# A graph network with routed experts on one core: source ranks summed on TensorE, expert layers transposed and in rolling order

## The chip, the cores and the metric

The kernel runs on one NeuronCore of a Trainium2 chip. The metric is device time in microseconds of one execution, taken as the median of several runs. Engines: TensorE (PE, with its weight loads PEld), VectorE (DVE), ScalarE (ACT), GpSimd (POOL), SyncE (SP). A row such as "L1197 PE" is line 1197 of the kernel.

## The reference

3125 nodes with 256 features, 53125 directed edges sorted by destination, each with 256 features. All is float32.

```python
h = layernorm(x)                                   # per node
raw = concat([h[idx], edge, h[idx] + edge, h[idx] * edge])   # per edge, 1024 wide
messages = raw @ W.T + b          # W_fwd with idx = src, W_back with idx = dst
agg = segment_mean(messages)      # forward to dst, backward to src
x = x + (layernorm(leaky_relu(agg) + h) * gamma + beta)
z = layernorm(x)
e = argmax(z @ router_w.T + router_b)              # one of 32 experts per node
x = x + relu(relu(z @ W1[e] + b1[e]) @ W2[e] + b2[e])        # 256 -> 64 -> 256
```

## The kernel before, in words

**Preparation (0 to 174 us).** The edges get a slot in a table ordered by source block (25 blocks of 128 nodes). VectorE compares all edges with a block (L712, into `member`), scans the hits into ranks (L648) and masks them (L655), five blocks at a time into the five parts of `rank`; GpSimd adds the masked ranks into `pos` (L429), and its count `pick_done` releases the next scan (L647). Then VectorE casts `pos` into the edge table (L742), takes the layer norm of x (statistics L683 and L686, normalising L693) and sums weights (L702). SP stores h (L286) and fills the experts' input table `rows_by_expert` with ones (L294). GpSimd clears the arena in three pieces: L431 when its adds are over, L433 when h has been stored, L437 when the edge slots are known and SP's 25 fills of the source table (L283, each waiting for the one before) have landed. VectorE goes on with the destination side (L708 to L803); a long operation of it there is L783. At the end TensorE transposes the summed weights (L1077), ScalarE copies them (L527), and the edge loop starts.

**Edge passes (174 to 1913 us).** 440 tiles of 128 edges by destination, then 440 by source: gather, product, one-hot matrix, two products on TensorE (L1089, L1090), addition into the arena.

**Node stage (1913 to 2142 us).** For 25 blocks: six transposes (L1103) twice and 12 products (L1110), leaky ReLU, two layer norms, router. SP loads h and x of each block (L369, L370); GpSimd adds beta to x (L496), and VectorE uses it at L941. Behind block 20 of them SP's queue holds the experts' weights (L355 to L361): per half of the experts two loads of w1, one of w2, one of b2, one of b1.

**Expert stage.** The nodes are sorted by expert into 56 tiles of 128 rows: VectorE works out the slots (up to L994), GpSimd scatters 25 blocks (L502). Then 14 turns of ES = 4 tiles, each step for four tiles before the next step: load (L383, one transfer of 128 KB per tile), two transposes to bring features onto partitions (L1168), copy on ScalarE (L599), bias product and two first-layer products of 64 columns (L1181, L1184), ReLU (L604), transpose of the hidden rows (L1192) and copy (L1023), second layer of 256 columns with the bias as a 65th row (L1197), ReLU on VectorE into `y2` (L1028), store from ScalarE's queue (L609). The transposes of the next turn are issued before the second layer of this one. The order is that of the loops, written by hand; each engine reads its tiles' weight offsets into registers once per four tiles (L1173).

**Output.** GpSimd gathers each block's result (L512) into one of four slots, VectorE adds x (L1038), SP stores (L387), and a gather waits until the store four blocks earlier has landed:

```python
if b >= 4:
    g.wait_ge(out_done[b % 4], 16 * (b // 4))
g.indirect_dma_start(out=yg[0:n, b % 4, :], ...
```

Of the kernel before, what the change touches and what calls it, by code (L numbers as in the profile page):

```python
# [5 lines left out]
ALU = mybir.AluOpType  # L6
ACT = mybir.ActivationFunctionType
# [23 lines left out]
B1_AT = W_AT + 2 * W_LEN  # L31
# [8 lines left out]
def gnn_ffn(nc, x, src, dst, edge, w_fwd, b_fwd, w_back, b_back, gamma, beta,  # L40
            router_w, router_b, w1, b1, w2, b2, out):
    assert RP * RC == E and FT % ES == 0 and B1_AT + 2 * NH <= SB and NX // 2 <= NBLK
    assert NBLK % RANKS == 0
    ctx = ExitStack()
    with ctx:
# [92 lines left out]
        def sm(i, cols=2 * NBLK, dt=F32):  # L138
# [28 lines left out]
        xt2, xT2, y2 = (X[:, i * ES * D:(i + 1) * ES * D].rearrange("p (s w) -> p s w", s=ES) for i in range(3))  # L167
        h2 = X[:, 12 * D:12 * D + ES * NH].rearrange("p (s w) -> p s w", s=ES)
        hT2 = X[:, 13 * D:13 * D + ES * P].rearrange("p (s w) -> p s w", s=ES)
        yg = xT2  # L170
# [8 lines left out]
        h_ready, h_out = sem("h_ready"), sem("h_out")  # L179
# [7 lines left out]
        pick_done = [sem(f"pick_done{d}") for d in range(2)]  # L187
# [36 lines left out]
        xt_in = [sem(f"xt_in{s}") for s in range(ES)]  # L224

        f_xT, f_xTc, f_h, f_hc, f_hT, f_hTc, f_o, f_oc = (
            sem(n) for n in ("f_xT", "f_xTc", "f_h", "f_hc", "f_hT", "f_hTc", "f_o", "f_oc"))
        ys_out = [sem(f"ys_out{s}") for s in range(ES)]
        tiles_known = sem("tiles_known")
        ones_row = sem("ones_row")  # L230
        y_in = [sem(f"y_in{s}") for s in range(4)]
        out_ready = sem("out_ready")
        out_done = [sem(f"out_done{s}") for s in range(4)]


        f_h_ps = [ps[s][:, 512:512 + NH] for s in range(ES)]
        f_hT_ps = [ps[s][0:NH, 512 + NH:512 + NH + P] for s in range(ES)]
        f_o_ps = [ps[s][:, 512 + NH + P:512 + NH + P + D] for s in range(ES)]
        tot_ps = [ps[d][:, 0:NBLK] for d in range(2)]
        base_ps = [ps[d][:, 512:512 + NBLK] for d in range(2)]  # L240
        dis_ps = ps[2][:, 512:513]
        blk_ps = [ps[3][:, 512:512 + TILES], ps[3][:, 0:TILES]]
# [12 lines left out]
        def _(sp):  # L255
# [23 lines left out]
            with sp.Fori(0, NBLK) as b:  # L279
# [5 lines left out]
            sp.wait_ge(h_ready, 1)  # L285
            sp.dma_start(h_dram.rearrange("(b p) d -> p b d", p=P),  # L286
                         h_sb.rearrange("p (b d) -> p b d", b=NBLK)).then_inc(h_out, 16)

# [4 lines left out]
            for c in range(D // P):  # L293
                sp.dma_start(xs_dram[:, c * P:(c + 1) * P].rearrange("(a p) w -> p a w", p=P),  # L294
                             ones_m[:, :].rearrange("p (a w) -> p a w", a=1).broadcast_to([P, FT, P])).then_inc(xs_init, 16)
# [49 lines left out]
            def weights():  # L345
# [5 lines left out]
                b1_v = b1.rearrange("(a c e) n -> a c e n", a=1, e=2)  # L351
                for e in range(2):
                    at_e = W_AT + e * W_LEN
                    for k in range(2):
# [5 lines left out]
                    sp.dma_start(S[0:1, 0:NX // 2, B1_AT + e * NH:B1_AT + (e + 1) * NH],  # L360
                                 b1_v[:, :, e, :]).then_inc(ffw_in, 16)  # L361


# [16 lines left out]
            with sp.Fori(0, FT // ES) as k:  # L380
                for s in range(ES):
                    sp.wait_ge(f_xT, ES * k + s + 1)
                    sp.dma_start(xt2[:, s, :], xs_dram[bass.ds((ES * k + s) * P, P), :]).then_inc(xt_in[s], 16)  # L383
            for b in range(NBLK):
                n = P if b < NBLK - 1 else TAIL
                sp.wait_ge(out_ready, b + 1)
                sp.dma_start(out[b * P:b * P + n, :], yg[0:n, b % 4, :]).then_inc(out_done[b % 4], 16)  # L387
            for s in range(4):
                sp.wait_ge(out_done[s], 16 * len(range(s, NBLK, 4)))

        @block.gpsimd
        def _(g):
# [29 lines left out]

            po = pos[0:RP, :]
            g.memset(po, 0.0).then_inc(pick_done[FROM], RANKS)
            with g.Fori(0, NBLK - RANKS + 1, RANKS) as b0:
                for j in range(RANKS):
                    g.wait_ge(masked[FROM], b0 + (j + 1))
                    g.wait_ge(pick_done[FROM], b0 + (j + RANKS))
                    g.tensor_tensor(po, po, rank[0:RP, j * RC:(j + 1) * RC], ALU.add).then_inc(pick_done[FROM], 1)  # L429
# [76 lines left out]
            for s in range(ES):  # L506
                g.wait_ge(ys_out[s], 16 * (FT // ES))
            for b in range(NBLK):
                n = P if b < NBLK - 1 else TAIL
                if b >= 4:  # L510
                    g.wait_ge(out_done[b % 4], 16 * (b // 4))
                g.indirect_dma_start(  # L512
                    out=yg[0:n, b % 4, :], out_offset=None, in_=ys_dram[:, :],
                    in_offset=bass.IndirectOffsetOnAxis(ap=slot_xi[0:n, b:b + 1], axis=0)).then_inc(y_in[b % 4], 16)

        @block.scalar
        def _(a):
# [5 lines left out]
            a.activation(sm(1, NBLK), sm(0, NBLK), ACT.Sqrt).then_inc(std_ready, 1)  # L523

# [71 lines left out]
            def rows_back(k):  # L596
                for s in range(ES):
                    a.wait_ge(f_xT, ES * (k + 1) + s + 1)
                    a.activation(xT2[:, s, :], ps[s][:, 0:2 * P], ACT.Copy).then_inc(f_xTc, 1)  # L599

            def hidden(k):
# [627 lines left out]
```

## Time and profile before

| | before |
|---|---|
| median of 3 runs | 2401.17 us (2398.81 to 2403.19) |
| profiled execution | 2403.32 us, its span 2401.5 us |
| TensorE busy | 1680.9 us (70%) |
| VectorE busy | 1585.9 us (66%) |
| GpSimd busy | 1435.0 us (60%) |
| ScalarE busy | 1126.9 us (47%) |

The span runs from the first to the last record of the profiled execution. Shares of busy time are averages over stages with different limits; so a change in one stage is read from that stage's rows. Matmul spans are modelled and overlap, so distances between starts say more than the durations. An indirect transfer shows on GpSimd, a plain one on the queue of the engine that issues it (SPq, ACTq). "[5.06 <-DVE PROH L836]" is the engine's idle time before the instruction and what ended it.

### The profile page before, as it was taken

The page shows a single profiled execution, that of the slowest core. Times are in us where ns is not written, and L with a number is a line of the kernel's source. Part 1 is how long each engine was busy: PE and PEld are TensorE (multiplying, and loading weights), DVE is VectorE, ACT ScalarE, POOL GpSimd, SP SyncE. Part 2 cuts the span into 40 slices and gives each one's busy share as a digit, 9 for nine tenths or more (in the row PEclk, how much of TensorE's full clock was granted, in tenths as well). Part 3 has the DMA queues.
Part 4 walks back from the last instruction along what each step waited for, and adds up shares of the span by engine and source line. Part 5 has one row for each costly group of instructions (what it writes and reads, how often), then busy time and mean ns, then how long its engine had stood idle before and what let it go on. Part 6 is the DMA issues. An engine that isn't in the chain of part 4 may idle for free.

```text
span 2401.5 us, 39779 instructions
## 1 busy us (share of the span) xinstructions
PE 1680.9 (70%) x5236; PEld 1006.5 (42%) x5237; DVE 1585.9 (66%) x3357; ACT 1126.9 (47%) x3350; POOL 1435.0 (60%) x1446
## 2 busy tenths in 40 slices
PE   0016666666666666666666999999999798853991
PEld 0013333333333333333333555555555487742881
DVE  8875656555555565555555899999999767761222
ACT  0017656666666666566665455555555343310210
POOL 4447777777777777777777777777777410004004
PEclk9998888889888888888888999999999999975665
DMA  5255555555555555555554677666766611502334
GB/s 192 79 170 158 152 151 153 153 151 152 153 152 153 152 151 153 152 151 154 151 156 113 189 201 198 204 197 202 204 197 203 138 36 31 101 8 80 105 96 124
DMA packets 322972, 349.05 MB, mean 145 GB/s; under 512 B 112687, under 2 KB 279183, under 8 KB 322701
## 3 DMA queue, kind: packets, MB, share of 16 engines
q1 hardware_dynamic: 248746, 164.85, 25.8%
q0 software_dynamic: 66144, 176.68, 24.6%
q10 hardware_dynamic: 8064, 7.34, 0.9%
q14 instruction: 14, 0.11, 0.0%
q8 instruction: 4, 0.07, 0.0%
HBM read 260.25 MB, written 91.71 MB: 147 GB/s over the span
## 4 chain that ended last, share of the span: by engine, by line
PE 30%; issue 23%; POOL 21%; DMA 13%; DVE 10%; DVEq 1%; POOLq 1%; SPq 1%; ACT 0%; ACTq 0%
PE ps L1089 14%; POOL X L454 12%; POOL rows_by_src L463 8%; PE ps L1090 7%; DMA rows_by_src<-X,slot_to 5%; DMA X<-to_table 4%; PE ps L1184 2%; DMA X<-h_rows,X 2%; PE ps L1197 1%; PE ps L1181 1%; PE ps L1110 1%; PE ps L1168 1%; POOL rows_by_expert L502 1%; DVE arena L648 1%; DMA X<-outputs_by_expert,rows 1%
## 5 line engine op out<-in xcount | busy, mean ns | idle before, releaser
L1089 PE MATMUL ps<-X,PROH 128*128 128x512 f32 x1760 | 1019.7, 663 | 415.5 <-DVE PROH L836 414.7
L454 POOL DMA_INDIRECT X<-h_rows,X x880 | 846.9, 962 | 322.3 <-issue 219.4
L851 DVE TENSOR_TENSOR arena<-arena,ps 128x769 f32 x880 | 835.1, 949 | 29.9 <-PE ps L1090 28.6
L836 DVE TENSOR_TENSOR PROH<-X 128x256 f32<-128x256 f32 x880 | 376.9, 428 | 441.7 <-DMA X<-h_rows,X 328.9
L535 ACT ACTIVATE PROH<-dist,ones_m 128x128 f32<-128x128 f32 x880 | 353.4, 402 | 610.6 <-PE ps L1090 578.5
L1089 PEld LDWEIGHTS ps<-X,PROH 128*128 128x128 f32 x1760 | 344.6, 209 | 554.0 <-DVE PROH L836 507.8
L1090 PEld LDWEIGHTS ps<-PROH 128*128 128x128 f32 x1760 | 360.5, 205 | 479.0 <-issue 479.0
L1090 PE MATMUL ps<-PROH 128*128 128x257 f32 x1760 | 561.2, 402 | 0.0
L463 POOL DMA_INDIRECT rows_by_src<-X,slot_to x440 | 446.4, 1015 | 134.1 <-issue 130.5
L532 ACT ACTIVATE dist<-iota_f,key_blk 128x128 f32<-128x128 f32 x440 | 176.6, 401 | 14.3
L532 ACT ACTIVATE dist<-iota_f,X 128x128 f32<-128x128 f32 x440 | 170.6, 388 | 11.3 <-DMA X<-rows_by_src 11.3
L550 ACT ACTIVATE key_blk<-key_dst,first_n 128x1 f32<-128x1 f32 x440 | 129.6, 295 | 53.9
L1110 PE MATMUL ps<-w_gnn,X 128*128 128x256 f32 x600 | 140.5, 384 | 0.0
L547 ACT ACTIVATE key_dst<-late,X 128x1 f32<-128x1 f32 x440 | 129.6, 295 | 14.4
L496 POOL TENSOR_TENSOR arena<-arena,X 128x256 f32 x25 | 17.9, 716 | 194.7 <-DMA arena<-in_x_dram 194.7
L544 ACT ACTIVATE late<-X,first_e 128x1 f32<-128x1 int32 x440 | 123.9, 282 | 16.8 <-DMA X<-to_table 10.4
L512 POOL DMA_INDIRECT X<-outputs_by_expert,rows x25 | 24.3, 972 | 173.3 <-DMA outputs_by_expert<-X 159.7
L1110 PEld LDWEIGHTS ps<-w_gnn,X 128*128 128x128 f32 x600 | 110.6, 191 | 13.7 <-DVE X L896 0.5
L1054 PE MATMUL ps<-small,ones_m 125*128 125x25 f32 x4 | 1.2, 392 | 129.6 <-DVE arena L712 129.6
L1023 DVE COPY X<-ps 64x128 f32<-64x128 f32 x56 | 12.9, 283 | 111.9 <-PE ps L1192 111.9
L1168 PE MATMUL ps<-ident,X 128*128 128x128 f32 x112 | 27.1, 421 | 52.8 <-DMA X<-rows_by_expert 52.8
L429 POOL TENSOR_TENSOR arena<-arena 125x425 f32<-125x425 f32 x25 | 37.5, 1501 | 41.5 <-DVE arena L655 39.9
(189 smaller groups left out, 1098.6 us busy)
## 6 DMA issues: line engine op xcount, KB each, us to landing
X<-rows_by_src SPq DMA_DIRECT2D x440, 129.0 KB, 2.4
X<-in_edge_attr_dram SPq DMA_DIRECT2D x440, 128.0 KB, 2.5
X<-h_rows,X POOLq DMA_INDIRECT x880, 3.2
rows_by_expert<-ones_m SPq DMA_DIRECT2D x2, 3584.0 KB, 31.9
X<-rows_by_expert SPq DMA_DIRECT2D x56, 128.0 KB, 2.3
outputs_by_expert<-X ACTq DMA_DIRECT2D x56, 128.0 KB, 1.7
X<-to_table SPq DMA_DIRECT2D x440, 3.0 KB, 2.8
rows_by_src<-X,slot_to POOLq DMA_INDIRECT x440, 2.9
```

What stands on the lines that cost most here:

```text
L454: g.indirect_dma_start(out=Xv[:, u, at_:at_ + D], out_offset=None, in_=table_rows[:, :], in_offset=bass.IndirectOffsetOnAxis(ap=Xi[:, u, 2 ...
L463: g.indirect_dma_start(out=from_dram[:, :], out_offset=bass.IndirectOffsetOnAxis(ap=slot_to[:, u:u + 1], axis=0), in_=Xv[:, u, D:D + SENT] ...
L532: a.activation(dist[:, (u % 2) * P:(u % 2 + 1) * P], iota_f[:, :], ACT.Square, bias=key).then_inc(dist_ready, 1)
L535: a.activation(OHv[:, u % RING, :], dist[:, (u % 2) * P:(u % 2 + 1) * P], ACT.Relu, scale=-1.0, bias=ones_m[:, 0:1]).then_inc(oh_ready, 1)
L544: a.activation(late[:, w:w + 1], Xi[:, u, 2 * D + EDGE:2 * D + EDGE + 1], ACT.Relu, scale=-1.0, bias=first_e[:, bass.ds(n, 1)]).then_inc(l ...
L547: a.activation(key_dst[:, w:w + 1], late[:, w:w + 1], ACT.Identity, scale=4096.0, bias=Xv[:, u, 2 * D + NDST:2 * D + NDST + 1]).then_inc(k ...
L550: a.activation(key_blk[:, u:u + 1], key_dst[:, w:w + 1], ACT.Identity, bias=first_n[:, bass.ds(n, 1)]).then_inc(key_done, 1)
L836: v.tensor_tensor(PRv[:, u % RING, 0:D], Xv[:, u, 0:D], Xv[:, u, D:2 * D], ALU.mult).then_inc(prod_ready, 1)
L851: v.tensor_tensor(sums, sums, ps[u % RING][:, 0:SW], ALU.add).then_inc(summed, 1)
L1089: nc.tensor.matmul(acc[:, 0:512], OHv[:, u % RING, :], Xv[:, u, 0:2 * D], start=True, stop=True)
L1090: nc.tensor.matmul(acc[:, 512:SW], OHv[:, u % RING, :], PRv[:, u % RING, :], start=True, stop=True).then_inc(mm_done, 1)
L1110: last = nc.tensor.matmul(ps[2][:, 0:D], ST[:, d, kk, :], w_gnn[:, (d * 6 + kk) * D:(d * 6 + kk + 1) * D], start=(d == 0 and kk == 0), sto ...
```

## The change

Six edits:

1. The sum of the masked source ranks moves from GpSimd to TensorE: 25 products with the identity accumulate in PSUM, and `rank_summed` releases the scans. Both loops are written out.
2. The layer norm's statistics move ahead of the ranks; the normalising moves from VectorE to ScalarE (scale and shift), and h's store and the two fills of `rows_by_expert` from SP's queue to ScalarE's.
3. b1 is loaded transposed, hidden units on partitions, in one transfer instead of two.
4. The first expert layer is computed transposed: the weights are the stationary operand, after a copy to a fixed place by VectorE, and the bias goes into ScalarE's ReLU. The bias product, the transpose of the hidden rows and its copy are gone.
5. Tiles run in rolling order: transposes two tiles ahead, first layer one ahead. Each tile has a product with the identity whose result is overwritten (`keep_awake`), and six such products run once after the twentieth scatter. Loads and stores are one transfer of 512 KB per four tiles, both on SP's queue; `y2` holds four tiles. All 56 tiles are written out.
6. The output has eight slots instead of four (`YG`).

```diff
@@ VectorE, ranks; GpSimd's loop of 25 adds and its memset of pos are removed @@
-                        v.wait_ge(pick_done[FROM], b + 1)
+                        if b >= RANKS:
+                            v.wait_ge(rank_summed, b - RANKS + 1)
...
@@ VectorE @@
                 if d == FROM:
+                    statistics()
                     ranks_by_src()
-                    done(v.tensor_copy(mt[0:RP, :, SLOT], pos[0:RP, :]))
-                    normalise_and_sum_weights()
+                    done(v.tensor_copy(mt[0:RP, :, SLOT], pos_ps))
+                    sum_weights()
@@ TensorE @@
+                if d == FROM:
+                    for b in range(NBLK):
+                        j = b % RANKS
+                        pe.wait_ge(masked[FROM], b + 1)
+                        nc.tensor.matmul(pos_ps, ident[0:RP, 0:RP], rank[0:RP, j * RC:(j + 1) * RC],
+                                         start=b == 0, stop=b == NBLK - 1).then_inc(rank_summed, 1)
@@ ScalarE @@
+            a.wait_ge(shift_ready, 1)
+            for b in range(NBLK):
+                a.activation(h_sb[:, b * D:(b + 1) * D], x_sb[:, b * D:(b + 1) * D], ACT.Identity,
+                             scale=sm(0, NBLK)[:, b:b + 1], bias=sm(2, NBLK)[:, b:b + 1]).then_inc(h_rows, 1)
+            a.wait_ge(h_rows, NBLK)
+            a.dma_start(h_dram ...).then_inc(h_out, 16)
+            for c in range(D // P):
+                a.dma_start(xs_dram ...).then_inc(xs_init, 16)
@@ SP, weights @@
+                sp.dma_start(b1T, b1.rearrange("e h -> h e"), allow_slow_non_contiguous=True).then_inc(ffw_in, 16)
@@ SP, expert stage @@
+            def load_rows(k):
+                if k >= 2:
+                    sp.wait_ge(f_xT, ES * (k - 1))
+                sp.dma_start(xt2[k % 2], xs_dram[k * ES * P:(k + 1) * ES * P, :] ...).then_inc(xt_in[k % 2], 16)
+            load_rows(0)
+            load_rows(1)
+            for k in range(GROUPS_X):
+                if k + 2 < GROUPS_X:
+                    load_rows(k + 2)
+                sp.wait_ge(f_oc, ES * (k + 1))
+                sp.dma_start(ys_dram[k * ES * P:(k + 1) * ES * P, :] ..., y2).then_inc(ys_out, 16)
@@ GpSimd @@
+                if b == NBLK - 6:
+                    g.nop().then_inc(most_sent, 1)
@@ ScalarE, per tile: copy of transposes (rows_back), ReLU with bias (hidden) @@
+                a.activation(hT2[0:NH, t % ES, :], f_hT_ps[t % 2], ACT.Relu, bias=b1T[:, bass.ds(e, 1)]).then_inc(f_hTc, 1)
@@ VectorE @@
+            def results(t):
+                if t % ES == 0 and t:
+                    v.wait_ge(ys_out, 16 * (t // ES))
+                v.wait_ge(f_o, t + 1)
+                v.tensor_scalar(y2[:, t % ES, :], f_o_ps[t % 3], 0.0, None, ALU.max).then_inc(f_oc, 1)
+            for t in range(FT + 2):
+                if t < FT:
...
+                    first_weights(t, at_[2 * (t % ES)])
+                if t >= 2:
+                    results(t - 2)
@@ TensorE @@
+            def layer_1(t):
+                pe.wait_ge(f_w1, t + 1)
+                pe.wait_ge(f_xTc, t + 1)
+                if t >= 2:
+                    pe.wait_ge(f_hTc, t - 1)
+                for kk in range(2):
+                    last = nc.tensor.matmul(f_hT_ps[t % 2], w1s[:, t % ES, kk * NH:(kk + 1) * NH],
+                                            xT2[:, t % ES, kk * P:(kk + 1) * P], start=(kk == 0), stop=(kk == 1))
+                last.then_inc(f_h, 1)
+            def keep_awake(t):
+                if t >= 3:
+                    pe.wait_ge(f_oc, t - 2)
+                nc.tensor.matmul(f_o_ps[t % 3], ident[:, :], arena[:, 0:D], start=True, stop=True)
+            pe.wait_ge(most_sent, 1)
+            for i in range(6):
+                nc.tensor.matmul(f_o_ps[i % 3], ident[:, :], arena[:, 0:D], start=True, stop=True)
...
+            for t in range(FT):
...
+                if t + 2 < FT:
+                    rows_T(t + 2)
+                if t + 1 < FT:
+                    layer_1(t + 1)
+                keep_awake(t)
+                layer_2(t, at_[2 * (t % ES)])
```

## Rows read from the trace of the kernel before

**Rows 1.** Windows by stage: length, busy us (instructions) per engine, clock, DMA share, GB/s

```profile
1913.00:2142.00 229.00, 190.24 (x1052) 165.53 (x1052) 160.91 (x481) 80.70 (x149) 17.91 (x25) 0.95 0.22 49
2198.70:2353.30 154.60, 149.44 (x616) 124.16 (x616) 36.27 (x112) 30.10 (x112) 0.00 (x0) 0.61 0.31 95
```

**Rows 2.** Chain of waits in the expert stage: start us, us, what

```profile
2211.58 1.66 PE ps L1168 x8
2213.25 1.73 PE ps L1197 x8
...
2218.77 0.61 PE ps L1181 x2
2219.39 1.04 PE ps L1184 x4
```

**Rows 3.** Timeline of the tail, GpSimd's gathers: start us, us, what

```profile
2355.36 0.96 POOL L512 DMA_INDIRECT X<-outputs_by_expert,rows  x1 [0.30 <-issue]
...
2390.40 1.57 POOL L512 DMA_INDIRECT X<-outputs_by_expert,rows  x1 [1.42 <-DMA out_dram<-X]
```

**Rows 4.** Timeline of the preparation, VectorE and GpSimd

```profile
8.58 1.33 DVE L708 TENSOR_SCALAR arena<-arena 125x425 int32<-125x425 int32 x1 [7.09 <-POOL before L418]
9.18 0.49 POOL L424 MEMSET arena<- 125x425 f32 x1
...
29.62 5.08 DVE L648 TENSOR_TENSOR_SCAN arena<-arena,small 125x425 f32<-125x425 f32 x5 [0.26 <-issue]
...
57.70 2.61 DVE L655 TENSOR_TENSOR arena<-arena 125x425 f32<-125x425 f32 x5
...
88.60 4.09 POOL L431 MEMSET arena<- 128x4797 f32 x1
88.69 4.39 DVE L742 CAST arena<-arena 125x425 int32<-125x425 f32 x1 [5.32 <-POOL arena L429]
...
123.22 10.77 POOL L433 MEMSET arena<- 128x12800 f32 x1 [30.52 <-DMA h_rows<-arena]
...
130.64 3.73 DVE L722 TENSOR_SCALAR arena<-arena 125x425 f32<-125x425 int32 x1
...
140.93 12.25 POOL L437 MEMSET arena<- 128x14587 f32 x1 [6.95 <-DVEq L768]
140.96 0.21 DVE L771 TENSOR_TENSOR_SCAN small<-ones_m,ps 128x25 f32<-128x25 f32 x1 [1.66 <-issue]
```

**Rows 5.** Timeline of the preparation, TensorE: two products of 440 columns

```profile
154.31 3.29 PE L1063 MATMUL ps<-arena,ones_m 24*128 24x440 f32 x4 [15.38 <-DVEq L786]
```

**Rows 6.** Timeline of the first edge pass, TensorE after a long gap

```profile
615.91 2.07 PE L1089 MATMUL ps<-X,PROH 128*128 128x512 f32 x2 [5.06 <-DVE PROH L836]
```

**Rows 7.** Groups by line, 0 to 174 us: count, busy us, mean ns, idle before

```profile
L693 DVE TENSOR_SCALAR arena<-arena,small 128x256 f32<-128x256 f32 x25 | 8.2, 403 | 0.0
```

**Rows 8.** DMA issues of the page: queue, count, KB each, median us to landing

```profile
outputs_by_expert<-X ACTq DMA_DIRECT2D x56, 128.0 KB, 1.7
...
h_rows<-arena SPq DMA_DIRECT2D x1, 3200.0 KB, 10.9
```

**Rows 9.** Line L355 (loads of w1), then timelines of GpSimd and VectorE

```profile
DMA to landing us min/median/max: 4.6/8.1/11.2
...
2093.51 0.72 POOL L496 TENSOR_TENSOR arena<-arena,X 128x256 f32 x1 [21.86 <-DMA arena<-in_x_dram]
...
2096.66 0.48 DVE L941 SCALAR_TENSOR_TENSOR arena<-X,small,arena 128x256 f32 x1 [0.35 <-DVE X L938]
```

**Rows 10.** Timeline of the node stage, TensorE: 12 product records, six transposes

```profile
1938.87 2.76 PE L1110 MATMUL ps<-w_gnn,X 128*128 128x256 f32 x12
1941.47 0.82 PE L1103 MATMUL ps<-ident,PROH 128*128 128x128 f32 x6
```

**Rows 11.** Line L1028's durations; line L1181, idle before it, us and times

```profile
L1028 DVE TENSOR_SCALAR X<-ps x56: 415/424/425, 2213.7 to 2351.1; 128x256 f32<-128x256 f32 x56
...
  issue: 6.4, 14
```

More of the change, by code:

```diff
@@ L30 @@
 W_LEN = 2 * NH + D
-B1_AT = W_AT + 2 * W_LEN
+GROUPS_X = FT // ES
+YG = 8
 NONE = -1048576.0
@@ L165, in gnn_ffn @@
         R3 = w_gnn[0:1, 0:FT * (NX - 1)]
[L167 to L170, printed above, removed]
+        xt2 = [X[:, i * ES * D:(i + 1) * ES * D].rearrange("p (s w) -> p s w", s=ES) for i in range(2)]
+        xT2, y2 = (X[:, i * ES * D:(i + 1) * ES * D].rearrange("p (s w) -> p s w", s=ES) for i in (2, 3))
+        w1s = PROH[:, 0:ES * P].rearrange("p (s w) -> p s w", s=ES)
+        hT2 = PROH[:, ES * P:2 * ES * P].rearrange("p (s w) -> p s w", s=ES)
+        yg = X[:, 0:YG * D].rearrange("p (s w) -> p s w", s=YG)
+        b1T = rows[0:NH, 360:360 + NX]
         ps = [ctx.enter_context(nc.psum_tensor(f"ps{i}", [P, 1024], F32)) for i in range(4)]
@@ L186, in gnn_ffn @@
         masked = [sem(f"masked{d}") for d in range(2)]
-        pick_done = [sem(f"pick_done{d}") for d in range(2)]
+        pick_done = {TO: sem("pick_done")}
         slots_ready = sem("slots_ready")
@@ L386, in _ @@
                 sp.wait_ge(out_ready, b + 1)
-                sp.dma_start(out[b * P:b * P + n, :], yg[0:n, b % 4, :]).then_inc(out_done[b % 4], 16)
-            for s in range(4):
-                sp.wait_ge(out_done[s], 16 * len(range(s, NBLK, 4)))
+                sp.dma_start(out[b * P:b * P + n, :], yg[0:n, b % YG, :]).then_inc(out_done[b % YG], 16)
+            for s in range(YG):
+                sp.wait_ge(out_done[s], 16 * len(range(s, NBLK, YG)))
         @block.gpsimd
@@ L421, in _ @@
             g.iota(mt[0:RP, :, EDGE], pattern=[[1, RC]], base=0, channel_multiplier=RC).then_inc(meta_id, 1)
[L423 to L429, printed above, removed]
             g.memset(arena[:, TILES_END:SCATTERED], 0.0).then_inc(zeroed, 1)
@@ L594, in _, with rows_back, hidden @@
                 turn(i)
[L596 to L601, printed above, removed]
[L602 to L617 removed]
+            def rows_back(t):
+                a.wait_ge(f_xT, t + 1)
+                if t >= ES:
+                    a.wait_ge(f_h, t - ES + 1)
+                a.activation(xT2[:, t % ES, :], f_xT_ps[t % 3], ACT.Copy).then_inc(f_xTc, 1)
+            def hidden(t, e):
+                a.wait_ge(f_h, t + 1)
+                if t >= ES:
+                    a.wait_ge(f_o, t - ES + 1)
+                a.activation(hT2[0:NH, t % ES, :], f_hT_ps[t % 2], ACT.Relu, bias=b1T[:, bass.ds(e, 1)]).then_inc(f_hTc, 1)
+            rows_back(0)
+            rows_back(1)
+            a.wait_ge(tiles_known, 1)
+            a.wait_ge(ffw_in, 16 * 9)
+            for t in range(FT):
+                if t % ES == 0:
+                    _, of = nc.values_load_multi_w_load_instructions(
+                        tile_ei[0:1, 2 * t:2 * (t + ES)], engines=[mybir.EngineType.Activation],
+                        min_val=0, max_val=(NX // 2 - 1) * SB + W_LEN,
+                        skip_runtime_bounds_check_because="a count of at most NX - 1 comparisons, scaled")
+                hidden(t, nc.s_assert_within(of[2 * (t % ES) + 1], 0, NX - 1,
+                                             skip_runtime_bounds_check_because="a count of at most NX - 1 comparisons"))
+                if t + 2 < FT:
+                    rows_back(t + 2)
         @block.vector
@@ L1201, in _, with rows_T @@
-            rows_T(0)
-            with pe.Fori(0, FT // ES - 1) as k:
-                layers(k, True)
-            layers(FT // ES - 1, False)
+            pe.wait_ge(ffw_in, 16 * 9)
+            def rows_T(t):
+                if t % ES == 0:
+                    k = t // ES
+                    pe.wait_ge(xt_in[k % 2], 16 * (k // 2 + 1))
+                if t >= 3:
+                    pe.wait_ge(f_xTc, t - 2)
+                for kk in range(2):
+                    last = nc.tensor.transpose(f_xT_ps[t % 3][:, kk * P:(kk + 1) * P],
+                                               xt2[t // ES % 2][:, t % ES, kk * P:(kk + 1) * P], ident[:, :])
+                last.then_inc(f_xT, 1)
@@ new lines, in _ @@
+            rows_T(1)
+            layer_1(0)
+            for t in range(FT):
+                if t % ES == 0:
+                    _, at_ = nc.values_load_multi_w_load_instructions(
+                        tile_ei[0:1, 2 * t:2 * (t + ES)], engines=[mybir.EngineType.PE],
+                        min_val=0, max_val=(NX // 2 - 1) * SB + W_LEN,
+                        skip_runtime_bounds_check_because="a count of at most NX - 1 comparisons, scaled")
+                if t + 2 < FT:
+                    rows_T(t + 2)
[3 more added lines that the diff above has]
+                layer_2(t, at_[2 * (t % ES)])
```

169 lines of the change are left out of this document (59 added, 110 removed).

## The prediction

> **What bounds the kernel now.** I read the windows by stage first, because the change touches four stages and leaves the two edge passes alone. [rows 1] gives two of them. The expert stage runs from 2198.70 to 2353.30 us; TensorE is busy 149.4 of its 154.6 us at a granted clock of 0.61, while VectorE and ScalarE are busy about 36 and 30 us. So TensorE is the bound there, and mostly at the lower of its two levels (cold, 1.2 GHz; warm is 2.4). In the node stage before it the clock is 0.95 with TensorE busy 83%.
>
> Next I read the chain of waits inside the expert stage [rows 2]. It never leaves TensorE: a cold bias product and its two first-layer products take 0.61 + 1.04 us per tile, eight transposes 1.66, and the eight records of four second-layer products 1.73 when warm (0.216 each: an f32 product of 256 columns is two records). No transfer ends a wait there.
>
> Then the timeline of the tail [rows 3]: GpSimd's gathers take 0.96 + 0.30 us when nothing holds them, but 23 steps from 2355.36 to 2390.40 take 35.0 us, 1.52 each, because with four slots a gather waits for the store of an earlier block.
>
> Last, the timeline of the preparation [rows 4]. VectorE and GpSimd work the source ranks by turns: the first scan starts at 29.62, and the cast that follows the last sum starts at 88.69 after waiting 5.32 us for GpSimd's add. That is 59.1 us. Alone, five scans take 5.08 and five masks 2.61 us. The rows show a second pattern: the cast L742 takes 4.39 us beside a 4.09 us clear by GpSimd, and L722 takes 3.73 us until the clear L433 is over, where the masks need 0.52 for the same 125x425.
>
> **Preparation, part by part.**
> - Ranks. One product per block replaces GpSimd's add. VectorE alone gives 5 x (5.08 + 2.61) = 38.5 us, and with the last product's tail about 40: the lower bound. For the upper bound the nearest row is a product of 440 columns that ran cold, 3.29 us for two [rows 5], so 1.59 us for 425 columns. Five sums then end 2.1, 3.7, 5.3, 6.9 and 8.5 us after the scans; each next scan waits for its buffer's sum, which makes a period of 9.5 us and 5.1 + 4 x 9.5 + 8.5 = 51.6 us in all. A 5.06 us gap in the first edge pass was followed by products at half speed [rows 6], and here a warm burst would leave TensorE idle about 4 us per turn. I take 45, near the middle: **-14** (bounds -19 to -7.5).
> - The clear L431 moves to the front, where a 0.49 us memset stood. L708 at 8.58 ran until that memset was over [rows 4], so I expect it to wait 3.6 us longer: **+3.6**. The cast L742 loses its neighbour: 4.39 to an estimated 0.55, **-3.85**.
> - The 25 normalising operations leave VectorE: **-8.2** [rows 7]. ScalarE does them beside the rank loop, which covers them even at 1 us each; without that cover they would delay h's store and then GpSimd's clear L433. One small product on VectorE is added, +0.2.
> - h's store now goes out some 50 us earlier, so L433's 10.77 us fall inside the rank loop and L722 is free of it: **-3.2**. Scans beside a clear show only in a small case: L771's 25-column scan takes 0.21 us beside L437 [rows 4]. I take no delay; the other end is the whole clear, +10.8.
> - Queues. h's store (3200 KB, 10.9 us [rows 8]) and the two fills leave SP for ScalarE's queue, behind the normalising. ScalarE has nothing else to do until the weight transposes. On SP the 25 serial fills of the source table pass them and share the engines; GpSimd's clear L437 waits for those fills too; it started at 140.93 and should now start near 115, so the fills have to be done by then. I take zero, at most +5. The statistics move ahead of the ranks and need x; at the rate of [rows 8] its 3 MB are in by about 20 us, and they are reached near 33.
>
> Sum: 3.6 + 0.2 - 14 - 3.85 - 8.2 - 3.2 = **-25.5 us**. The wait that stays is VectorE's L783 behind L437, and the weight transposes after it.
>
> **Node stage.** Two loads of b1 become one transposed load behind the weights on SP's queue. The next block's input waits behind it; GpSimd adds it at 2093.51 + 0.72 and VectorE wants it at 2096.66, so 2.1 us are spare after 0.35 of its own wait [rows 9]. If it moves as 64 rows, the cost is nothing. If each element is a piece, it has as many as a load of w1, 2048, whose landing took 4.6 us at best [rows 9]. I take **+2** (0 to +6).
> The Trainium skill (DMA: Bandwidth & Descriptors, Rules for kernel authors) says that a strided last dimension becomes one descriptor per element, which speaks against this edit; by it the sum would stand at the upper reading of this term, and no run here shows it yet.
>
> **Expert stage.** Per tile TensorE now has two transposes, two first-layer products of 128 columns, one filler and one second-layer product of 256. Bias product and transpose of the hidden rows are gone. Warm, the node stage gives 2.60 us for 12 records of 256 columns (from 1938.87 to 1941.47) and 0.82 for six transposes [rows 10]: 0.217 and 0.137. A tile is 2 x 0.137 + 4 x 0.137 + 4 x 0.217 = 1.69 us, of which the filler is 0.43. Four tiles are 6.8 us, 95 us in 14 groups.
>
> But a new wait appears. y2 holds one group, and its first result waits until the group's single store has landed. While it waits, VectorE's next weight copies stand behind it, and TensorE gets only two tiles ahead. A store of 128 KB lands in 1.7 us and h's 3200 KB in 10.9 [rows 8], so 512 KB are an estimated 2.9. The loop is then: store 2.9, two semaphores 0.2, a result 0.42 [rows 11] and a copy 0.2 (estimate), handover 0.1, first layer, filler and second layer 1.41, the next whole tile 1.69, handover and result 0.52: 7.44 us per group. I take 7.6. The first group starts with a 512 KB load (3.4) and runs cold: about 20 us with its store. Sum 20 + 13 x 7.6 = 119 against 154.6: **-35.6** (bounds: 107 at 7.1 a group and a warm start, 128 at 8.2). The six products started after the twentieth scatter I price at nothing: they take about 5.2 us cold, while five scatters at 1.26, their landing and the 3.4 us load still lie ahead, a gap of over 4.5 us, and after 5 us the clock was down [rows 6]. ScalarE and VectorE are hidden: their 30 and 36 us of before grow by two 0.2 us operations per tile at most. SP's loads go ahead of stores that are not due yet.
>
> **Tail.** With four slots a slot's round took 4 x 1.52 = 6.1 us; eight gathers at 1.26 take 10.1, so none waits for a slot: 23 x 1.26 = 29.0 instead of 35.0, **-6.0**. The last gather's own path stays.
>
> **Sum.** -25.5 + 2 - 35.6 - 6.0 = -65.1. The profiled execution took 2403.32 us, 2.15 above the median; against the median 2401.17 that gives **2336 us**.
>
> **Rivals.**
> 1. **The store decides.** If 512 KB land only in the 4.6 us that w1's load needed at best, each group is 1.7 longer, +24: 2360. For it: w1's load has as many KB and a median of 8.1. Against: its pieces are 256 B, here they are 1 KB.
> 2. **The clock alternates as before.** At 0.61 a share of 0.22 of the time is warm; a cold tile is below put at 3.26 us, so 0.22/1.69 + 0.78/3.26 is a tile per 2.71 us, 152 in all. With 6.4 us of TensorE's own register loads (14 waits [rows 11]) and 8.4 for first load, first copy and last store: 167, +12 instead of -36, 2383. Against it: the old order falls back to the lower level in the 64-column products [rows 2], and these are gone; the node stage, with 6 transposes to 12 records [rows 10], held 0.95.
> The Trainium skill (TensorE: Matmul & The Clock Gate, Part 4: PE-mode transpose) says transposes do not count as busy for the clock, which by itself speaks for this rival; the 0.95 of the node stage, with its transposes, speaks against it here.
> 3. **Slower: the clock never rises in the expert stage.** Cold, transposes are 0.21 a record and first-layer records 0.275 [rows 2], those of 256 columns 0.434: 0.42 + 1.10 + 1.74 = 3.26 us a tile, 183 + 6.4 + 8.4 = 197, +43. The rest of the change is worth -29.5, so 2414. It decides once the stage passes 184 us, a tile of 3.02 us; the filler is then 49 us of pure cost.
>
> **Chances.** Forecast 0.60 (its own range 2316 to 2357, from the bounds of ranks, b1 and group period), store 0.14, alternating clock 0.14, cold 0.08, anything else 0.04. The range 2316 to 2384 takes in the first three. A measurement of this kernel can tell about 0.2% from no change: faster 0.89, within 0.03 (cold at the low end of its price), slower 0.08.
>
> **What would show it.** Right: edge loop starting near 149 us; L742 and L722 near 0.55 and L708 near 5 us; expert stage near 119 us at a clock above 0.9, first result of each group released by outputs_by_expert; gathers 1.26 us apart. Wrong: second-layer records near 0.43 us after the first group, a store landing above 4 us, a scan lengthened by L433, or VectorE waiting for the block input behind b1.

## The result, and the profile after

The changed kernel takes 2345.4 us (median of four executions, 2333.9 to 2347.7) where the kernel before took 2402.2 beside it: a ratio of 0.9745, with a 95% interval of 0.9721 to 0.977. Nine later executions of this kernel lay between 2334.7 and 2403.0 us, the longer ones at a lower mean clock (0.885 down to 0.853), and ratios here use only executions within 1.5% of the fastest. The profiled execution took 2347.74 us, with a span of 2346.0 against 2401.5 before. The 55.5 us between the spans split at three points: the first load of the expert stage is issued 30.1 us earlier (of that, 29.7 are there when the edge loop starts), the stage itself is 19.7 us shorter, and what follows its last store is 5.7 us shorter.

**Preparation.** The timeline of VectorE, GpSimd and TensorE in the kernel after, to be laid beside [rows 4]:

```profile
8.59 4.98 DVE L724 TENSOR_SCALAR arena<-arena 125x425 int32<-125x425 int32 x1 [7.18 <-POOL before L426]
9.19 4.13 POOL L431 MEMSET arena<- 128x4797 f32 x1
...
44.29 5.08 DVE L665 TENSOR_TENSOR_SCAN arena<-arena,small 125x425 f32<-125x425 f32 x5
...
57.78 3.84 PE L1085 MATMUL ps<-arena,ident 125*125 125x425 f32 x10 [2.34 <-DVE arena L673]
...
65.32 6.36 PE L1085 MATMUL ps<-arena,ident 125*125 125x425 f32 x10 [3.69 <-DVE arena L673]
...
68.42 10.77 POOL L433 MEMSET arena<- 128x12800 f32 x1 [55.09 <-DMA h_rows<-arena]
...
75.56 5.32 DVE L665 TENSOR_TENSOR_SCAN arena<-arena,small 125x425 f32<-125x425 f32 x5
...
85.30 0.90 DVE L759 CAST arena<-ps 125x425 int32<-125x425 f32 x1 [1.88 <-PE ps L1085]
...
104.89 0.55 DVE L738 TENSOR_SCALAR arena<-arena 125x425 f32<-125x425 int32 x1
...
121.70 12.25 POOL L437 MEMSET arena<- 128x14587 f32 x1 [42.52 <-DMA rows_by_src<-arena]
122.28 11.92 DVE L812 TENSOR_SCALAR first_e<-arena 128x440 f32<-128x440 f32 x1
```

The rank loop is 41.0 us long (44.29 to 85.30) instead of 59.1. Ten records of rank sums take 3.84 us in a burst at the upper clock and up to 6.36 after an idle 3.69 us. Scans beside the clear L433 take 5.32 for five against 5.08, so that cover held. What had not been foreseen stands in the last two lines: GpSimd waits for the serial fills until 121.70, and its clear then holds VectorE's L812 for 11.9 us.

**Expert stage.** Windows: stretch, length, busy us (instructions) per engine, clock, DMA share, GB/s. The first line is the whole stage and answers to the second of [rows 1]:

```profile
2168.64:2303.55 134.91, 121.51 (x560) 86.32 (x560) 31.08 (x109) 41.81 (x112) 0.00 (x0) 0.84 0.35 110
2174.00:2182.00 8.00, 8.00 (x40) 5.66 (x40) 1.77 (x6) 3.10 (x9) 0.00 (x0) 0.85 0.21 68
...
2198.00:2206.00 8.00, 5.87 (x32) 4.29 (x31) 1.68 (x6) 2.34 (x7) 0.00 (x0) 1.00 0.45 133
2262.00:2270.00 8.00, 5.71 (x29) 4.22 (x28) 1.61 (x6) 2.24 (x6) 0.00 (x0) 0.91 0.46 133
2270.00:2278.00 8.00, 8.00 (x24) 5.27 (x23) 1.23 (x5) 1.49 (x4) 0.00 (x0) 0.50 0.19 66
2286.00:2294.00 8.00, 8.00 (x23) 5.53 (x23) 1.12 (x4) 1.86 (x5) 0.00 (x0) 0.50 0.19 66
```

The first tiles run at 0.50, then the clock is up, and it is 0.50 again from about 2268.7 until the end, with TensorE never idle there. A tile is 128 rows, warm is the clock at 1.00 and cold at 0.50. The two windows with only 5.9 and 5.7 us of TensorE hold a gap each. TensorE's timeline shows them:

```profile
2204.67 0.65 PE L1211 MATMUL ps<-X,PROH 128*64 128x128 f32 x4 [2.13 <-DVE PROH L1039]
2205.25 0.70 PE L1218 MATMUL ps<-arena,ident 128*128 128x256 f32 x2
...
2268.13 0.68 PE L1211 MATMUL ps<-X,PROH 128*64 128x128 f32 x4 [2.29 <-DVE PROH L1039]
2268.74 1.22 PE L1218 MATMUL ps<-arena,ident 128*128 128x256 f32 x2
2269.76 1.06 PE L1222 MATMUL ps<-arena,PROH 65*128 x2
```

Behind the first gap the filler still takes 0.70 us for its two records, behind the second 1.22. A warm tile starts every 1.87 us, a cold one every 3.48 (the filler at 2268.74, the next at 2272.22). Both gaps end with a weight copy of VectorE that stood behind a late store. The transfers of the 3 us from an ordinary store's issue and from the late one's (a queue with packets, MB and share of the DMA engines; a transfer with count, KB and median us to landing; q8 is a queue that carries instructions, 8 blocks in 0.13 MB on the page, so 16 KB each):

```profile
q1 hardware_dynamic: 545, 0.54, 54.5%
...
outputs_by_expert<-X SPq DMA_DIRECT2D x1, 512.0 KB, 3.0
...
q8 instruction: 1, 0.02, 3.5%
...
outputs_by_expert<-X SPq DMA_DIRECT2D x1, 512.0 KB, 5.0
```

Twelve stores land in 2.9 to 3.2 us; the third (issued at 2199.08) takes 5.0 and the eleventh (2262.39) 5.1, and these two are the only ones with an instruction block in their 3 us. Groups between them follow each other at 7.66 us.

**Tail.** Gathers without a wait for a slot; they answer to [rows 3]:

```profile
2331.75 0.95 POOL L513 DMA_INDIRECT X<-outputs_by_expert,rows  x1 [0.30 <-issue]
2333.00 0.94 POOL L513 DMA_INDIRECT X<-outputs_by_expert,rows  x1 [0.30 <-issue]
```

### The profile page after: what moved, and what is told of

Read it like the earlier page. It is cut to its first block, busy times and chain, and to the rows that moved or that the text cites. A ratio compares the mean times of both kernels' runs of the same rounds, so it can differ in the third digit from the quotient of the medians.

```text
span 2346.0 us, 38912 instructions
## 1 busy us (share of the span) xinstructions
PE 1679.4 (72%) x5242; PEld 982.4 (42%) x5242; DVE 1561.6 (67%) x3332; ACT 1150.4 (49%) x3375; POOL 1394.4 (59%) x1420
## 4 chain that ended last, share of the span: by engine, by line
PE 29%; POOL 23%; issue 22%; DMA 12%; DVE 10%; DVEq 1%; POOLq 1%; SPq 1%; ACT 0%; ACTq 0%
PE ps L1119 15%; POOL X L454 12%; POOL rows_by_src L463 9%; PE ps L1120 8%; DMA rows_by_src<-X,slot_to 4%; DMA X<-to_table 3%; DMA outputs_by_expert<-X 2%; DMA X<-h_rows,X 1%; PE ps L1140 1%; PE ps L1218 1%; PE ps L1211 1%; POOL rows_by_expert L502 1%; POOL X L513 1%; DVE arena L665 1%; PE ps L1222 1%
## 5 line engine op out<-in xcount | busy, mean ns | idle before, releaser
L1045 DVE TENSOR_SCALAR X<-ps 128x256 f32<-128x256 f32 x56 | 23.7, 423 | 128.0 <-PE ps L1222 92.2
L613 ACT ACTIVATE X<-ps 128x256 f32<-128x256 f32 x56 | 21.5, 384 | 115.8 <-PE ps L1201 115.8
L502 POOL DMA_INDIRECT rows_by_expert<-arena,rows x25 | 25.7, 1030 | 53.5 <-DVEq L1012 46.2
L847 DVE CUSTOM_DVE_ANT_0 slot_to<-X,away 128x4 uint16<-128x4 uint16 x220 | 35.6, 162 | 30.0 <-DVE away L844 0.2
```

## Experiments

**The changed kernel once more, and with its instruction stream moved.** Three runs ask whether the two late stores belong to the instruction blocks. The first has no edit.

> The changed kernel once more, nothing altered. Theory: in the expert stage the long stores are set by where PE's 16 KB instruction blocks end in its stream, so they come back at the same groups: the third and the eleventh of the 14 stores land in about 5 us, the other twelve in 3.0, PE idles about 2 us after each, and after the second the clock falls to 0.50 and stays there; the stage (first load's issue to last store's landing) is 135 us again and the time 2345. Rival, chance traffic: the long stores come at other groups or not at all, and the stage is anything between 115 and 140 us.

Measured: ratio 0.9746 (0.971 to 0.9781). Its profile (span 2351.5) has the third and the eleventh store late again, gaps of 1.55 and 2.42 us behind them, and the clock at 0.50 from the second gap to the end. Its first group ran cold, which moved everything by 5 us, and the same two stores were late: the place goes with the program, not with the hour. The nine times, 2334.7 to 2403.0, were not expected by either theory.

```diff
+            for i in range(48):
+                pe.nop()
             pe.wait_ge(most_sent, 1)
```

> 48 empty instructions ahead of PE's six warm-up products, half of the 96 or so that PE issues for a group, in a stretch where PE idles for 25 us. Theory (instruction blocks): the third and the eleventh store now land in 3.0 us; the fetches that fell between stores, ahead of the sixth and the ninth, move by half a group into the fifth and perhaps the eighth, which land in 4 to 5 us; the clock falls or holds by what comes after those, so the time is 2325 to 2347. Rival (chance, or the rows that the store carries): the same stores are late as in the unaltered run, or no order can be seen.

Measured: ratio 0.977 (0.9741 to 0.9799), and the page counts 38912 instructions as for the unaltered kernel: empty instructions don't reach the program, so this is a third profile of the same kernel. Third and eleventh store late (5.0 and 4.6 us), gaps of 2.13 and 1.73 us, clock down at the second. The run says nothing on the shift; the next repeats it with instructions that stay.

```diff
+            for i in range(48):
+                pe.nop().then_inc(disorder_sum, 1)
             pe.wait_ge(most_sent, 1)
```

> 48 instructions that do nothing but count up a semaphore nobody waits for any more, on PE ahead of its six warm-up products (empty ones without a signal had left the program as it was). Half of the 96 or so that PE issues for a group. Theory (PE's 16 KB instruction blocks make the stores late): the third and the eleventh store land in 3.0 us, and the blocks that came in between stores, near the sixth and the eighth, now meet others, so one or two of the stores four to nine land in 4 to 5 us. Rival (the blocks only happen to be near): the third and the eleventh store are late again.

Measured: 2333.59 us in one execution. The third and the eleventh store land in 3.0 and 3.2 us; now the eighth is late, and it has a block in its 3 us (these, and below them TensorE's line behind the store). The eleventh meets a block too, but one that came 2.5 to 3 us behind its issue:

```profile
q8 instruction: 1, 0.02, 2.3%
...
outputs_by_expert<-X SPq DMA_DIRECT2D x1, 512.0 KB, 4.3
```

```profile
2244.61 0.65 PE L1211 MATMUL ps<-X,PROH 128*64 128x128 f32 x4 [1.44 <-DVE PROH L1039]
```

Instructions added to TensorE's stream moved the blocks, so these are TensorE's. In all 13 profiles with this stage (182 stores), the 15 stores that took 3.8 to 5.2 us have a block within 3 us of their issue, and no other store took over 3.3. Of 14 blocks that came in the first 2.5 us behind an issue 13 went with a late store; of ten that came 2.5 to 3 us behind it, two (4.7 us each). The gap of 1.44 us did not bring the clock down: it is 1.00 from 2182 to 2286, and the stage, from 2169.34 to 2289.2, is 120 us.

**A second results buffer.** A result waits for the store of the group before last (the second counter starts at `ys_at`):

```diff
+        y2 = [y2a, w_gnn[:, 0:ES * D].rearrange("p (s w) -> p s w", s=ES)]
...
-                if t % ES == 0 and t:
-                    v.wait_ge(ys_out, 16 * (t // ES))
+                if t % ES == 0 and k >= 2:
+                    v.wait_ge(ys_out[k % 2], ys_at[k % 2] + 16 * (k // 2))
```

> A second buffer for a group's results, in the product weights' columns that are free by then: groups alternate, and a result waits for the store of the group before last. Theory (the store of 512 KB is what a warm group waits for last, and its late landing is what lets the clock fall): no result waits for a store, a group takes about 4 x 1.69 + 0.3 = 7.1 us instead of 7.67, late stores cost nothing, the clock stays at 1.0, the stage is 12 + 14 x 7.1 = 111 to 116 us and the time 2322 to 2328 (ratio to the kernel before 0.967 to 0.970). Rival (the clock falls on its own, whatever the stores do): the stage keeps a stretch of 25 us or more at 0.50, and is 128 us or more; time above 2337.

Measured: 0.9693 (0.9673 to 0.9712); three executions at 2327.8 to 2331.4, two at 2382.2 and 2383.4. The profiled one is a long one, and shows where the time is:

```profile
2182.00:2290.00 108.00, 108.00 (x312) 72.85 (x311) 18.07 (x62) 23.14 (x62) 0.00 (x0) 0.50 0.23 76
2300.00:2334.00 34.00, 34.00 (x183) 24.98 (x182) 10.29 (x35) 13.22 (x36) 0.00 (x0) 1.00 0.38 124
```

No store is waited for, TensorE is never idle in these two stretches, and yet the clock is 0.50 for 108 us and then rises with nothing changed in the work. The theory falls in its second half: a gap is not needed for a low clock. A group takes 13.91 us cold and 7.46 warm, not 7.1. The tile of 1.87 us, not the store, sets all but 0.2 us of the 7.66 that a group took with one buffer.

**Without the filler.** `keep_awake(t)` is not called; layer 2 takes over its wait.

> The filler product of each tile left out, the six warm-up products kept. Theory (the filler is what holds the clock): with 0.43 us of 1.87 gone from each tile PE idles more, the clock goes to and fro or falls soon, and in a cold stretch a tile takes 3.48 - 1.15 = 2.3 us: stage 130 to 137 us, time 2340 to 2347. Rival (the filler is only load, the clock would hold without it): tile 1.4 to 1.5 us warm, but the store of 2.96 us and the load bound a group at about 6.5 us: stage near 105 us, time 2316.

Measured: 0.9815 (0.9759 to 0.987); three executions at 2366.6 to 2369.0, one at 2342.8. In the profiled one the clock never rises, over 144 us with TensorE busy throughout:

```profile
2174.00:2318.00 144.00, 144.00 (x439) 91.84 (x438) 31.59 (x108) 40.63 (x110) 0.00 (x0) 0.50 0.28 92
```

A cold group takes 10.49 us. The theory's time was missed by 20 us: it expected a mix. So busy time as the profile counts it did not raise the clock in this execution. The Trainium skill (TensorE: Matmul & The Clock Gate, Part 4: PE-mode transpose) says that a transpose on TensorE does not count as busy in the same way and does not bring up the full clock; these windows agree with it as far as they go, with 1.00 of busy share at 0.50, but no run here tells transposes from the small products.

**A longer warm-up.** Is the level at which the stage begins what TensorE did ahead of it? First with 32 products in place of six, let go at the sixth scatter:

```diff
-                if b == NBLK - 6:
+                if b == NBLK - 20:
...
-            for i in range(6):
+            for i in range(32):
```

> 32 warm-up products instead of six, let go 14 scatters earlier, so that PE works through until the first rows land. Theory (the clock at which the stage begins is what PE's work right ahead of it left, and six products with 10 us of idle time behind them leave nothing): the granted clock is above 0.9 when the first rows are transposed, the first group takes 8 us instead of 15, no execution runs the stage at 0.50 from its start, and times are 2330 to 2350, the high end where the clock falls after a late store. Rival (the level in the stage doesn't follow what PE did ahead): executions spread from 2334 to 2400 as for the unaltered kernel.

Measured: 2329.5, 2334.2, 2385.8 and 2388.2 us, so the rival's spread. The profile (of the quickest) shows that TensorE was not busy up to the stage, as the test meant it to be:

```profile
2142.00:2150.00 8.00, 8.00 (x39) 7.04 (x38) 0.00 (x0) 0.00 (x0) 6.04 (x7) 1.00 0.28 98
2158.00:2166.00 8.00, 0.00 (x0) 0.00 (x0) 0.00 (x0) 0.00 (x0) 4.20 (x4) 0.50 0.22 71
```

Dense products did raise the clock, ran twice as quickly by that, were done by about 2152, and left 18.7 us of idle time. The late store moved again, to the tenth (3.9 us, with the block), with a gap of 1.10 us behind it and no fall.

> The second results buffer together with the 32 warm-up products. Theory (with a warm start and no wait for a store nothing lets the clock fall): the clock is 1.0 through all 14 groups, a group takes 7.1 to 7.5 us, the stage is 108 to 114 us and all executions are at 2320 to 2332. Rival (the clock falls or stays low for no reason that PE's idle time shows): some executions above 2370, and a profile with 50 us or more at 0.50 with PE busy in every window.

Measured: one execution of six at 2331.6, five at 2374.7 to 2385.6. The rival is right: with no gap anywhere in the stage, the profiled execution has 112 us at 0.50 with TensorE busy throughout, then 1.00.

> The same without the filler product of each tile. Theory (the filler is needed to hold a clock that is up): PE idles between tiles while it is warm, the clock falls within the stage, cold tiles take 2.5 us, and the stage is 125 to 145 us: 2340 to 2366. Rival (once the clock is up the filler is only load): tiles of 1.45 us, a group of 6 to 6.5 us set by its load of 3.9 us and by the chain, stage 95 us, time 2305 to 2315.

Measured: 0.9858 (0.984 to 0.9875), 2366.2 to 2372.0; the stage is cold from 2174 to 2318, as without the second buffer. It began cold, so it does not test the holding of a clock that is up.

**A warm-up that lasts until the rows are there.** GpSimd signals after each of its last 20 scatters, and TensorE does 12, then three for each, then 20 products, 86 in all (not 83, as the expectation has it):

```diff
-                if b == NBLK - 6:
+                if b >= NBLK - 20:
...
+            for n in range(1, 21):
+                pe.wait_ge(most_sent, n)
+                for i in range(12 if n == 1 else 20 if n == 20 else 3):
```

> 83 warm-up products instead of six, paced by a signal that GpSimd gives after each of its last 20 scatters: 12, then three per scatter, then 20 that reach to where the first rows land. The 32 of the earlier run had raised the clock, were done 20 us early by that, and left it to fall. Nothing else is altered: one results buffer, one filler per tile. Theory (the stage keeps the level at which it begins, until a late store's gap of about 2 us): the clock is 1.0 at the first transposes, the first group takes 8 us, no execution runs its first ten groups at 0.50; times 2328 to 2350 with none above 2360. Rival (the level in the stage is not set by what ran ahead): part of the executions again at 2374 to 2400.

Measured: 0.9721 (0.9708 to 0.9733); five executions at 2332.4 to 2342.4, one at 2375.0. The clock is 1.00 when the stage begins; in the profiled execution it falls behind the second store, which is late with the block (4.4 us), and comes back 14 us later:

```profile
2199.24 0.38 PE L1201 MATMUL ps<-ident,X 128*128 128x128 f32 x2
2201.23 0.65 PE L1211 MATMUL ps<-X,PROH 128*64 128x128 f32 x4 [1.61 <-DVE PROH L1039]
2201.81 1.03 PE L1218 MATMUL ps<-arena,ident 128*128 128x256 f32 x2
...
2212.05 1.22 PE L1218 MATMUL ps<-arena,ident 128*128 128x256 f32 x2
...
2215.52 0.77 PE L1218 MATMUL ps<-arena,ident 128*128 128x256 f32 x2
```

The first group was not quicker: the products reach to 2178.5, past the landing of the rows.

> The paced warm-up products, the second results buffer, and no filler product. Theory (the filler is what holds a clock that is up): the stage begins at 1.0, the clock falls within the first groups, cold tiles of 2.5 us follow, the stage is 130 to 145 us and the time 2350 to 2366. Rival (the filler is needed for the rise alone): the clock holds, tiles 1.45 us, a group 6 to 6.5 us, stage 90 to 97 us, time 2303 to 2315.

Measured: 0.9607 (0.9593 to 0.9621), four executions at 2306.1 to 2309.4. My theory is wrong here and the rival right, but for the group, which is quicker still:

```profile
2150.00:2174.00 24.00, 24.00 (x113) 21.15 (x112) 0.00 (x0) 0.00 (x0) 13.75 (x14) 1.00 0.26 86
2174.00:2182.00 8.00, 7.42 (x40) 6.11 (x39) 0.00 (x0) 1.22 (x4) 0.00 (x0) 1.00 0.32 110
2182.00:2260.00 78.00, 78.00 (x436) 53.58 (x433) 31.24 (x107) 40.43 (x109) 0.00 (x0) 1.00 0.54 169
```

A group takes 5.72 us, 1.74 less than with filler and two buffers (7.46): four fillers of 0.43. Begun warm and without gaps, the stage needed no filler to stay warm: the same work per tile kept 0.50 for 144 us in the runs that began cold and 1.00 for 78 us here.

**Two parts undone.** The rank sums go back to GpSimd, with the clear L431 behind them (the two can't be told apart here); `YG` is 4 again:

> Two parts of the change undone, to be read each in its own stretch of the trace. The ranks are summed on GpSimd again (with the clear that the change had moved ahead of them behind them again), while the normalising stays on ScalarE: theory (the loop of 41 us goes back to 59, less the 3.5 us by which the statistics no longer run beside a clear): the edge loop's first load goes from 144.7 to 157 to 162 us; rival (another chain, over the slowed fills and the last clear, sets that start by itself): below 150. Four gather buffers instead of eight: theory: gathers 1.5 us apart again and 47 to 48 us from the last store's landing to the end, instead of 42; rival (the gathers are quicker for another reason, such as the buffers' place): 1.26 apart and 42.

Measured: 2406.2 us in one execution, with a cold stage of which nothing is read here. The edge loop's first load is at 174.77, as before the change (174.39) and 12.8 us later than my theory's latest. The timeline of VectorE and GpSimd behind the sums:

```profile
101.45 4.09 POOL L438 MEMSET arena<- 128x4797 f32 x1
101.54 15.09 DVE L766 CAST arena<-arena 125x425 int32<-125x425 f32 x1 [5.57 <-POOL arena L437]
105.48 10.76 POOL L440 MEMSET arena<- 128x12800 f32 x1
```

The loop is 60.9 us again (40.64 to 101.54), and the cast now stands 15.1 us behind both clears, since h's store is long done and nothing holds the second one back. 19.9 for the loop and 14.2 for the cast, less 3.65 for the earlier start, come to 30.4, about the 30.1 us. So the normalising taken off VectorE and the early store of h are worth nothing while GpSimd sums the ranks and clears behind them. The ranks without the other two were not run. The tail from the first gather to the end is 46.8 us against 42.2, with the steps of [rows 3] that wait for out_dram back: the eight slots are worth 4.6.

**What was learnt, together.** Paced warm-up, two buffers, no filler, and the clear of 4.1 us held until the statistics are done:

```diff
+            g.wait_ge(shift_ready, 1)
             g.memset(arena[:, TILES_END:SCATTERED], 0.0).then_inc(zeroed, 1)
```

> Paced warm-up products, second results buffer and no filler as in the run before, and in the preparation one wait more: the clear of 4.1 us that stood beside the statistics now waits until they are done and runs beside the rank scans. Theory (the clear took the statistics 3.6 us because both want the same port, and scans have run beside a clear at their own pace): the first aggregate of 25 takes 1.8 us instead of 5, the rank loop stays at 41 us, the edge loop's first load is at 141 to 143 instead of 144.7 to 146.5, and the time is 2303 to 2307, 0.9605 or less of the kernel before, with the clock at 1.0 through the stage in every execution. Rival (the clear takes from the scans what it gave back): loop 44 us, first load 145 or later, time 2306 to 2312.

Measured: 2303.9 us (2294.6 to 2305.7), 0.9577 (0.9552 to 0.9601). Five scans beside that clear keep their time, and statistics are done 4.0 us earlier:

```profile
40.27 5.08 DVE L668 TENSOR_TENSOR_SCAN arena<-arena,small 125x425 f32<-125x425 f32 x5
40.42 4.10 POOL L433 MEMSET arena<- 128x4797 f32 x1 [31.09 <-DVE small L712]
...
69.73 6.58 PE L1089 MATMUL ps<-arena,ident 125*125 125x425 f32 x10 [3.69 <-DVE arena L676]
```

But the loop took 43.6 us instead of 41.0, as two of its five bursts of sums ran cold from the start (6.55 and 6.58 us), and the edge loop's first load, at 143.19, came between the two theories. The stage is 93 us; the twelfth store met a block and took 5.1 us, and with two buffers nobody waited for it.

## Why the prediction came out as it did

- **Total.** 2336 forecast, 2345.4 measured: right in sign, inside the range and inside the forecast's own range, from terms of which the largest did not hold in the profiled execution. That was partly luck: the preparation gained 4 us more than forecast and the expert stage 16 less, and six of the nine later executions took 2379 to 2403 us, above the forecast's own range.
- **Preparation, -25.5: measured -29.7.** The loop was 41.0 us where I took 45, near the lower bound, and two of the five bursts of sums ran warm throughout; these 4 us are the difference. The front clear (4.98 for L724), the cast (0.90) and L722, now L738 (0.55), came as priced. The price of zero for the queues came near, but the wait that stayed is not the one that I named: the 25 fills ended near 121.7, not 115, and the clear behind them no longer held L783 (now L800, 0.91 us for two instead of 11.16) but the later L812, 11.92 us where it had taken 0.45. That exchange cost 1.2 us. Undoing the ranks, with the clear's place, cost all 30 us, so these terms were not independent, as the sum had them: without the ranks' part the others gained nothing.
- **Node stage, +2: nothing seen.** The transposed load landed in 8.2 us, two plain ones before in 7.9 each, and VectorE waited for no block input. Of the two readings the trace shows the second, each element a piece: the load has 32 x 64 = 2048 elements, and between 2060 and 2063 us 2096 packets of under 512 B pass, 1567 of them in one microsecond that moves 0.04 MB. This agrees with the rule of the Trainium skill (DMA: Bandwidth & Descriptors, Rules for kernel authors), one descriptor for each element of a strided last dimension. The pieces came, and the +2 us priced for them did not show.
- **Expert stage, -35.6: measured -19.7. This is the step that failed**, and in it the sentence that a stage of this order of work is warm after its first group. The store's 2.9 us were right (3.0), and the start, up to the first store's landing, was 2 us quicker (18.1 against 20). The group period came out right (7.6 forecast, 7.66 measured) from parts that were not: a tile is 1.87 us and not 1.69, so TensorE was nearly the bound and the store decided only 0.2 us, as the second buffer shows. What the forecast lacked were the last ten tiles, cold at 3.48 us each while they were whole (31.2 us together, against 17.2 for the last ten in the run with 48 instructions more, so 14 us), and two late stores, some 4 us. Two of the prediction's own signs of being wrong are there: second-layer products back at half speed (1.06 us for two records instead of 0.60), and stores landing above 4 us. Where the clock stays up, as in the run with 48 instructions more (one execution), the stage is 120 us against the forecast's 119 and the time 2333.6.
- **Rivals.** The store's own length (1) did not decide. The alternating clock (2) is what happened in part, in one long block and not as before. The cold stage (3) was given 8% and is real: 108 us cold in the profile of the second buffer, 13.9 us a group, 3.48 a tile, above its price of 3.26. Its sign, slower by over 0.2%, did not come: the longest execution of nine is 2403.0, about the time before.
- **Warm-up at nothing: as forecast.** Six products end before 2150, TensorE idles for 25.5 us behind them, and the stage starts at 0.50. No run leaves the six out.
- **Tail, -6.0: measured -5.7** (-5.3 from the first gather on), gathers 1.25 us apart; 4.6 in the run that undid it.

Shown by experiment: that late stores go with TensorE's instruction blocks (moved, they moved), and that the fillers are load once the clock is up. Not tried apart: which part of edits 4 and 5 brought the expert stage's 19.7 us. Seen but not tried apart: that every fall of the clock inside the expert stage of the changed kernel and its variants came right behind a gap (2.29, 2.42, 1.73 and 1.61 us). Gaps of 2.13 (twice), 1.55, 1.44 and 1.10 us passed without a fall, so length alone does not decide. Open: why the same program begins the stage warm in one execution and cold for over 100 us in another. With a warm-up that lasts until the stage, all three profiles begin it at 1.00, and 14 of 15 executions have short times. One chip ran both kinds: 3 of 14 executions were short with 32 products and some 19 us of idle time behind them, 5 of 5 in the last run.

## What to carry to other kernels

Price a stage at both clock levels and ask what is on TensorE in the microseconds right before it: dense products that reach up to its start were worth more than a filler in every tile, which costs its full time once the clock is up. When a loop is written out, its instruction blocks become transfers that can delay others, so leave no transfer with a single buffer and no slack on the path. Undo one part of a change before crediting each with its own term: here the gain of two parts was gone without the third.

## What the hardware did that I had not expected

- TensorE can be busy in every window for 144 us and stay at 0.50, with two transposes, two products of 64-column weights and one of 256 columns per tile; of 32 dense products (128x128 by 128x256) that began at 2135.8, the first ran at 0.50 and those from 2141 on at 1.00.
- A store of 512 KB that a 16 KB instruction block of TensorE fell into landed in 3.8 to 5.2 us instead of 3.0, in 13 of 14 cases where the block came in its first 2.5 us. The Trainium skill (Runtime: NRT & Kernel Launch, Instruction fetch mechanics) says that the cost of crossing a 16 KiB boundary of instructions is mostly hidden. Five blocks in the changed kernel's stage, of which two met a store, agree with that "mostly": TensorE does not stop at the other three, behind these two it idled for 2.13 and 2.29 us.
- A cast on VectorE stood for 15.1 us behind two clears by GpSimd, while scans of the same size beside a clear took 5.08 to 5.32 us for five, against 5.08 without one.
